# Head-by-head attention weights, and gate and up parts made during the last heads, in an attention and expert block

## Chip, cores and metric

One core of one Trainium2 chip runs the whole program. The metric is the device time of one execution in microseconds (us), the median of several runs. The engines are TensorE (PE), VectorE (DVE), ScalarE (ACT), GpSimd (POOL) and SyncE (SP), which issues most of the transfers.

## The reference, cut to what matters

```python
mod = (silu(c) @ wmod).reshape(8, 6, 1, 256)              # sa, ca, ga, sb, cb, gb
h = layernorm(x) * (1 + ca) + sa                          # x: 8 batches x 256 tokens x 256
q, k, v = h @ Wq.T + bq, h @ Wk.T + bk, h @ Wv.T + bv     # 16 query heads, 4 key heads, D = 128
sq, sk = elu(q) + 1, elu(k) + 1                           # linear attention
attn = (sq @ (sk.T @ v)) / (sq @ sk.sum() + 1e-6)         # per head
x = x + ga * (attn @ Wo.T)
h = layernorm(x) * (1 + cb) + sb
top_w, top_idx = top_k(softmax(h @ router_w.T + bias), 4) # 16 experts, 4 of them for a token
out_e = (silu(h @ gate_e) * (h @ up_e)) @ down_e          # inner size 224
x = x + gb * sum(top_w * out_e[top_idx])
```

## The kernel before

**Precision.** Every product is made of three float32r products: each operand is a high part (a rounded copy, made by ACT, `copy_hi`, L765) and a low part (the operand less its high part, a subtraction on DVE, `split`, L999, or on POOL).

**Attention.** Batches go in four pairs of 512 tokens (`j` = 0 to 3), and each pair in sixteen heads (`h`). All five engines have the same loop over pairs and heads, written out in full, with the instructions of each engine in a fixed order, and semaphores between them. For a head, PE makes Q (`Q(j, h + 2)`, six products of 512 columns), ACT its negative part and exponential (L867, L869), DVE the elu (L1215), ACT its high part `sq_hi`, POOL its low part `sq_lo` (L1515), PE the product with the folded state (`heads_out`, twelve products of 258 columns), and DVE reads the row sums (L1223, L1227) and adds the four chunks to the pair's sum (L1239). In the same head, PE folds one more piece of the state with Wo (`fold`), ACT and DVE split it into parts. The next pair's keys and values are made in the heads of a pair, so in the last pair (`j` = 3) there are none.

**What lies beside the heads.** In the heads of pair `j` the pair `j - 1` goes through its second layernorm and the router: `x1` on POOL (heads 0 and 1), statistics on DVE (heads 2 and 3, `ln2_stats`, `ln2_spread`), the root on POOL (head 4, `ln2_rstd`), normal rows on ACT (heads 5 and 6, `ln2_rows`), rows `h2` on POOL (heads 7 to 10, L1537 and L1539), turns and logits on PE (`TURN_AFTER`, `TURN_FIRST`, `LOGITS_IN`, after heads 6, 8 and 9), choices, one-hot, mask, ranks, shares, gates and slots on DVE (heads 10 to 15). The rows of pair `j - 2` are scattered to their experts in DRAM (`xs_dram`) by POOL, sixteen indirect DMAs for a pair, in heads 2 to 13 (`SENT_AT`, L1557). Pair 2's scatters come after the heads: six, then pair 3's root and h2 rows, then ten.

**Weights of the experts.** SP issues the load of gate and up weights (`gu_raw`, sixteen experts of 448 KB) at the start of pair 3's heads, and of down weights (`dn_raw`) at their end. The high parts `gu_hi` lie where Wq and Wo had been, so ACT makes all sixteen after the last Q and the last fold. Wq and Wo are four tensors (`wq_hi`, `wq_lo`, `wo_hi`, `wo_lo`), filled from sixteen staged pieces in the first pair. The low parts `gu_lo` overwrite `gu_raw` (`gate_up_lo`, DVE): two each in heads 14 and 15, then twelve after the heads, and then `down_lo` for sixteen experts.

**Experts.** Tokens lie in `xs_dram` by expert and are read as 80 tiles of 128 rows. The table of the first 32 tiles is found from pairs 0 to 2 (`full_counted`, `full_found`, `full_copied`), after the heads. SP's first tile load waits for that table, for pair 3's `h2` rows and for all scatters of pairs 0 to 2. PE waits for every `gu_lo` and `dn_lo` (`gw_lo`) before its first tile. Each tile's result is added into DRAM by an indirect DMA of POOL. Pair 3's router steps and its scatters lie between the first 25 tiles.

The waits of ACT and the calls of DVE behind the heads, before:

```python
            act.wait_ge(s["gu_in"], 16 * E)
            wait_filled(act, "fold", j, H // 2 - 1, 1)
            high_parts(gu_hi, gu_raw, 0, E)
...
            gate_up_lo(LO_EARLY + 1, E - 2)
            logits(j)
            choices(j)
            gate_up_lo(E - 2, E)
            down_lo(0, E)
```

## Time and profile before

| what | value |
|---|---|
| median of 3 runs | 694.56 us (693.82 to 699.49) |
| the profiled execution | 692.51 us |
| its span | 690.7 us |
| busy: PE, DVE, ACT, POOL | 576.5, 454.4, 377.1, 390.5 us |
| granted clock of PE, mean | 0.924 |

The span is what the engines' records cover; the execution's time is 1.8 us longer. A share of busy time is a mean over stages: here prologue (to about 80 us), four pairs of heads (to about 400 us), a stretch without tile work, the tiles, and the sum at the end. A timeline row gives start, duration, engine, line, operation, output and inputs, and, in brackets, the idle time ahead of it with what ended it.

### The profile page before, as it was taken

The numbers are of one execution on the slowest core, as the hardware profiler recorded it, in microseconds if no ns is written. First come the engines' busy times: TensorE is split into PE (matmuls) and PEld (weight loads), VectorE is DVE, ScalarE is ACT, GpSimd is POOL, SyncE is SP. The second block draws the span as 40 slices with busy tenths as digits, with TensorE's granted clock in tenths as the row PEclk, the third lists the DMA queues.
The fourth block names the chain that finished last, engine by engine and source line by source line (L and its number), as shares of the span: only waits on it lengthen the run. The fifth ranks groups of instructions, "written<-read, shape, count | busy, mean of one in ns | idle before, by whom it ended". The sixth has DMA issues, their size and how long they took to land.

```text
span 690.7 us, 13448 instructions
## 1 busy us (share of the span) xinstructions
PE 576.5 (83%) x3388; PEld 487.3 (71%) x3389; DVE 454.4 (66%) x1378; ACT 377.1 (55%) x836; POOL 390.5 (57%) x413
## 2 busy tenths in 40 slices
PE   4898999999999999999899603299998999999900
PEld 3486788887787877888788502188877888889900
DVE  3513887678868788587987889567534455555518
ACT  4425776757756566654676676155544555555500
POOL 0324454326444286565668659347887777777720
PEclk9968999999999999999999955599999999999965
DMA  8211210803001021020094570248886767667669
GB/s 250 78 53 61 77 47 3 305 0 78 1 1 62 1 62 34 17 95 34 30 358 160 194 216 24 89 82 146 191 183 113 111 111 108 109 109 120 87 150 369
DMA packets 55895, 74.58 MB, mean 108 GB/s; under 512 B 7001, under 2 KB 43225, under 8 KB 55585
## 3 DMA queue, kind: packets, MB, share of 16 engines
q1 hardware_dynamic: 41248, 54.49, 25.8%
q0 software_dynamic: 14592, 19.44, 17.2%
q8 instruction: 25, 0.41, 0.3%
q14 instruction: 30, 0.24, 0.1%
HBM read 45.80 MB, written 30.49 MB: 110 GB/s over the span
## 4 chain that ended last, share of the span: by engine, by line
PE 50%; DMA 14%; DVE 13%; POOL 9%; issue 7%; ACT 4%; SPq 2%; DVEq 0%; POOLq 0%; ACTq 0%
DMA ys_dram<-y_sb,y_home 10%; PE ps_m L498 6%; PE ps_m L500 6%; PE ps_m L499 6%; PE ps_q L498 3%; PE ps_q L500 3%; PE ps_q L499 3%; PE ps_q L586 3%; POOL xs_dram L1557 3%; PE ps_d L498 3%; PE ps_q L590 2%; PE ps_q L588 2%; PE ps_d L499 2%; PE ps_d L500 2%; DVE wst L1239 2%
## 5 line engine op out<-in xcount | busy, mean ns | idle before, releaser
L1515 POOL TENSOR_TENSOR sq_lo<-qe,sq_hi 128x512 fp32r<-128x512 f32 x64 | 82.3, 1285 | 113.8 <-ACT sq_hi L765 110.5
L1615 POOL DMA_INDIRECT ys_dram<-y_sb,y_home x80 | 124.9, 1561 | 32.0 <-POOL carry_y L1614 16.8
L498 PE MATMUL ps_d<-kvwo,sq_hi 128*128 128x258 f32 x256 | 75.9, 297 | 12.7 <-POOL sq_lo L1515 6.8
L1215 DVE SCALAR_TENSOR_TENSOR qe<-ps_q,bq_sb,qe 128x512 f32<-128x512 f32 x64 | 47.9, 748 | 42.8 <-ACT qe L869 42.1
L1557 POOL DMA_INDIRECT xs_dram<-x_sb,pair_slots x64 | 66.1, 1033 | 16.0 <-issue 14.4
L867 ACT ACTIVATE qe<-ps_q,nbq_sb 128x512 f32<-128x512 f32 x64 | 44.0, 687 | 56.8 <-PE ps_q L590 56.6
L499 PE MATMUL ps_d<-kvwo,sq_hi 128*128 128x258 f32 x256 | 73.0, 285 | 0.0
L500 PE MATMUL ps_d<-kvwo,sq_lo 128*128 128x258 f32 x256 | 72.9, 285 | 0.0
L999 DVE TENSOR_TENSOR xT_lo<-ps_d,xT_hi 128x256 fp32r<-128x256 f32 x80 | 34.0, 425 | 54.0 <-ACT xT_hi L765 53.8
L498 PE MATMUL ps_q<-gu_hi,xT_hi 128*128 x160 | 65.8, 411 | 1.8 <-DVE xT_lo L999 1.7
L990 ACT ACTIVATE y_sb<-ps_m,y_gate 128x256 f32<-128x256 f32 x80 | 38.0, 475 | 53.3 <-DMA ys_dram<-y_sb,y_home 29.5
L498 PEld LDWEIGHTS ps_d<-kvwo,sq_hi 128*128 128x128 f32 x256 | 48.7, 190 | 23.9 <-POOL sq_lo L1515 21.3
L499 PE MATMUL ps_q<-gu_lo,xT_hi 128*128 x160 | 59.0, 369 | 0.0
L500 PE MATMUL ps_q<-gu_hi,xT_lo 128*128 x160 | 59.0, 369 | 0.0
L586 PE MATMUL ps_q<-hT_hi,wq_hi 128*128 128x512 f32 x128 | 54.4, 425 | 0.0
L498 PE MATMUL ps_m<-dn_hi,mT_hi 112*128 x160 | 51.7, 323 | 0.5 <-issue 0.4
L588 PE MATMUL ps_q<-hT_lo,wq_hi 128*128 128x512 f32 x128 | 51.8, 405 | 0.0
L977 ACT ACTIVATE silu<-ps_q 128x224 f32<-128x224 f32 x80 | 28.7, 358 | 42.3 <-PE ps_q L500 42.3
L590 PE MATMUL ps_q<-hT_hi,wq_lo 128*128 128x512 f32 x128 | 51.6, 403 | 0.0
L1239 DVE SCALAR_TENSOR_TENSOR acc<-ps_d,rn,acc 128x256 f32<-128x256 f32 x120 | 49.8, 478 | 1.3 <-DVE rn L1227 0.3
L765 ACT ACTIVATE sq_hi<-qe 128x512 fp32r<-128x512 f32 x64 | 40.2, 628 | 19.1 <-DVE qe L1215 19.0
L1239 DVE SCALAR_TENSOR_TENSOR wst<-ps_d,rn,wst 128x256 f32<-128x256 f32 x120 | 49.8, 478 | 1.1
(236 smaller groups left out, 1711.3 us busy)
## 6 DMA issues: line engine op xcount, KB each, us to landing
xt<-xs_dram SPq DMA_DIRECT2D x80, 136.5 KB
gu_raw<-w_gu SPq DMA_DIRECT2D x16, 448.0 KB
x_sb<-x_in SPq DMA_DIRECT2D x8, 512.0 KB, 3.9
ys_dram<-wst SPq DMA_DIRECT2D x16, 256.0 KB, 4.4
y_all<-ys_dram SPq DMA_DIRECT2D x16, 256.0 KB, 6.2
dn_raw<-w_down SPq DMA_DIRECT2D x2, 1344.0 KB, 10.5
xs_dram<-xs_dram SPq DMA_DIRECT2D x16, 136.5 KB
wst<-wqT SPq DMA_DIRECT2D x8, 256.0 KB, 3.5
```

The source lines that it names most:

```text
L498: pe.matmul(dst, l_hi, r_hi, start=first, stop=False)
L499: pe.matmul(dst, l_hi, r_lo, start=False, stop=False)
L500: return pe.matmul(dst, l_lo, r_hi, start=False, stop=last)
L586: pe.matmul(dst, wq_hi[:, k, hd], hT_hi[j % 2][:, k, :], start=(k == 0), stop=False)
L588: pe.matmul(dst, wq_hi[:, k, hd], hT_lo[j % 2][:, k, :], start=False, stop=False)
L590: last = pe.matmul(dst, wq_lo[:, k, hd], hT_hi[j % 2][:, k, :], start=False, stop=(k == KT - 1))
L867: act.activation(qe[:, g % 2, :], ps_q[:, g % 2, :], ACT.Relu, bias=nbq_sb[:, g % H:g % H + 1], scale=-1.0).then_inc(s["q_neg"], 1)
L1215: dve.scalar_tensor_tensor(qe[:, g % 2, :], ps_q[:, g % 2, :], bq1_sb[:, g % H:g % H + 1], qe[:, g % 2, :], ALU.add, ALU.max).then_inc(s[" ...
L1239: dve.scalar_tensor_tensor(dst, ps_d[:, c, 0:HID], rn[:, r, c:c + 1], dst, ALU.mult, ALU.add).then_inc(s["acc_done"], 1)
L1515: pool.tensor_tensor(sq_lo[:, g % 2, :], qe[:, g % 2, :], sq_hi[:, g % 2, :].bitcast(F32), ALU.subtract).then_inc(s["sq_lo"], 1)
L1557: pool.indirect_dma_start(xs_dram, bass.IndirectOffsetOnAxis(pair_slots[:, c, k:k + 1], 0), rows_of(j)[:, c, :], None).then_inc(s["scatter ...
L1615: pool.indirect_dma_start(ys_dram[(place - 2) % SUMS], bass.IndirectOffsetOnAxis(y_home[:, col:col + 1], 0), y_sb[:, r, :], None, bounds_c ...
```

## The change

Wq and Wo become one tensor `w_heads`, in which everything of a head lies together (4096 bytes of a partition: Wq and Wo, high and low). The pieces of `gu_hi` (3584 bytes for an expert) lie over it from its start, so those of the first heads can be written while later heads are still to come. ACT makes them in the heads 3 to 15 of the last pair (`HI_AT`), DVE eight low parts in heads 4 to 8 and 13 (`LO_AT`), POOL two in heads 11 and 12 (`LO_POOL_AT`), DVE the last six after the heads. The gate and up load counts on four semaphores, of four experts each.

Pair 2's router steps move: statistics, root, normal rows and h2 rows one head sooner; turns and logits one head sooner, ranks two; choices from head 10 to 9, one-hot and mask into 10, shares and gates into 11, counts and slots into 12 (from 11 to 15). `full_counted` and `full_found` come into DVE's heads 14 and 15. POOL's scatters of pair 1 come in heads 2 to 10 and seven of pair 2's in heads 13 to 15; behind the heads come seven, the root, two, and then pair 3's h2 rows. ACT makes ten of the sixteen high parts of down before the normal rows of pair 3, without waiting for its x1; DVE makes ten of down's low parts before pair 3's logits and choices.

```diff
+DN_FREE = 10
...
-            wq_hi, wq_lo = (sb(n, [P, KT, H * D], F32R) for n in ("wq_hi", "wq_lo"))
-            wo_hi, wo_lo = (sb(n, [P, H, HID], F32R) for n in ("wo_hi", "wo_lo"))
+            w_heads = sb("w_heads", [P, H, 2, 2, HID], F32R)
...
-        TURN_AFTER, TURN_FIRST, LOGITS_IN, RANKS_AFTER = 6, 8, 9, 12
+        TURN_AFTER, TURN_FIRST, LOGITS_IN, RANKS_AFTER = ((6, 6, 6, 5), (8, 8, 8, 7), (9, 9, 9, 8), (12, 12, 12, 10))
...
-        def piece_of(n, wq, wo):
+        def piece_of(n, part):
             quad, m = n // 4, n % 4
             if m < 2:
-                return wq[:, m, quad * STAGE:(quad + 1) * STAGE]
-            return wo[:, 4 * quad + 2 * m - 4:4 * quad + 2 * m - 2, :].rearrange("p h n -> p (h n)")
+                return w_heads[:, 4 * quad:4 * quad + 4, 0, part, m * D:(m + 1) * D]
+            return w_heads[:, 4 * quad + 2 * m - 4:4 * quad + 2 * m - 2, 1, part, :]
+
+        def staged(n):
+
+            return wst[:, n % 2, :].rearrange("p (h n) -> p h n", h=4 if n % 4 < 2 else 2)
+
+        LOADED = 4
+        HI_AT = {3: (0, 2), 4: (2, 4), 5: (4, 6), **{h: (h, h + 1) for h in range(6, E)}}
+        LO_AT = {4: (0, 1), 5: (1, 2), 6: (2, 4), 7: (4, 5), 8: (5, 7), 13: (9, 10)}
+        LO_POOL_AT = {11: (7, 8), 12: (8, 9)}
+        LO_LEFT = 10
+        POOL_LOW = 2
+        assert all(e < (min(h, H - 3) + 3) * 4 * HID * 4 // (KT * 2 * FF * 4) for h, (_, e) in HI_AT.items() if h < H - 3)
...
-                    with sp.Fori(0, E) as e:
-                        sp.dma_start(gu_raw[:, bass.ds(e, 1), :, :], w_gu[bass.ds(e, 1), :, :].rearrange("a (k p) n -> p a k n", p=P)
-                                     ).then_inc(s["gu_in"], 16)
+                    for e in range(E):
+                        sp.dma_start(gu_raw[:, e, :, :], w_gu[e].rearrange("(k p) n -> p k n", p=P)).then_inc(s[f"gu_in{e // LOADED}"], 16)
...
-                w_hi, w_lo = (w[:, 2 * hp:2 * hp + 2, :].rearrange("p h n -> p (h n)") for w in (wo_hi, wo_lo))
-                product(dst, kvT_hi[j % 2][:, b, gd], kvT_lo[j % 2][:, b, gd], w_hi, w_lo, True, True).then_inc(s["misc_ready"], 1)
+                w_hi, w_lo = (w_heads[:, 2 * hp:2 * hp + 2, 1, part, :] for part in range(2))
+                product(dst.rearrange("p (h n) -> p h n", h=2), kvT_hi[j % 2][:, b, gd], kvT_lo[j % 2][:, b, gd], w_hi, w_lo, True, True).then_inc(s["misc_ready"], 1)
...
+                    wq_hi, wq_lo = (w_heads[:, h, 0, part, k * D:(k + 1) * D] for part in range(2))
...
-                    if j and h in (5, 6):
-                        ln2_rows(j - 1, 2 * h - 10)
+                    if j and h + (j == PAIRS - 1) in (5, 6):
+                        ln2_rows(j - 1, 2 * (h + (j == PAIRS - 1)) - 10)
                     if j + 2 < PAIRS and h in (8, 9):
                         ln1_rows(j + 2, 2 * h - 16)
                     if j == 0 and h < 8:
                         piece_hi(8 + h)
-                    if j and h == 10:
+                    if j and h + (j == PAIRS - 1) == 10:
                         weights(j - 1)
+                    if j == PAIRS - 1 and h in HI_AT:
+                        first, end = HI_AT[h]
+                        act.wait_ge(s[f"gu_in{(end - 1) // LOADED}"], 16 * LOADED)
+                        act.wait_ge(s["q_ready"], min(g + 3, PAIRS * H))
+                        for e in range(first, end):
+                            copy_hi(gu_hi[:, e, :, :], gu_raw[:, e, :, :]).then_inc(s["gw_hi"], 1)
             j = PAIRS - 1
-            act.wait_ge(s["gu_in"], 16 * E)
-            wait_filled(act, "fold", j, H // 2 - 1, 1)
-            high_parts(gu_hi, gu_raw, 0, E)
+            act.wait_ge(s["d_ready"], H * PAIRS)
+            act.wait_ge(s["slots_made"], j)
+            act.wait_ge(s["dn_in0"], 32)
+            high_parts(dn_hi, dn_raw, 0, DN_FREE)
             ln2_rows(j, 0)
             ln2_rows(j, 2)
-            act.wait_ge(s["d_ready"], H * PAIRS)
-            act.wait_ge(s["slots_made"], j)
-            act.wait_ge(s["x1_made"], CH)
-            act.wait_ge(s["dn_in0"], 32)
-            high_parts(dn_hi, dn_raw, 0, 4)
             turn(j, 0)
             turn(j, 1)
-            high_parts(dn_hi, dn_raw, 4, DN_EARLY)
+            act.wait_ge(s["x1_made"], CH)
+            high_parts(dn_hi, dn_raw, DN_FREE, DN_EARLY)
...
-                if j and h == 2:
+                if j and h + (j == PAIRS - 1) == 2:
                     ln2_stats(i, 0, 2)
-                if j and h == 3:
+                if j and h + (j == PAIRS - 1) == 3:
                     ln2_stats(i, 2, PC)
                     ln2_spread(i)
-                if j and h == 5:
+                if j and h + (j == PAIRS - 1) == 5:
                     ln2_shift(i)
                 if j + 2 < PAIRS and h == 4:
                     ln1_stats(j + 2, 0, 2)
@@ -1196,19 +1209,36 @@
                     ln1_spread(j + 2)
                 if j + 2 < PAIRS and h == 7:
                     ln1_shift(j + 2)
-                if j and h == 10:
-                    choices(i)
-                if j and h == 11:
-                    one_hot(i)
-                if j and h == 12:
-                    chosen(i)
-                if j and h == 13:
-                    counted(i)
-                    shares(i)
-                if j and h == 14:
-                    gates_sent(i)
-                if j and h == 15:
-                    slots(i)
+                if j == PAIRS - 1:
+                    if h == 9:
+                        choices(i)
+                    if h == 10:
+                        one_hot(i)
+                        chosen(i)
+                    if h == 11:
+                        shares(i)
+                        gates_sent(i)
+                    if h == 12:
+                        counted(i)
+                        slots(i)
+                    if h == 14:
+                        full_counted()
+                    if h == 15:
+                        full_found()
...
-                    if j == PAIRS - 1 and h >= H - 2:
-                        gate_up_lo(LO_EARLY // 2 * (h - H + 2), LO_EARLY // 2 * (h - H + 3))
...
+                    if j == PAIRS - 1 and h in LO_AT:
+                        gate_up_lo(*LO_AT[h])
...
             ln2_spread(j)
-            full_counted()
+            full_copied()
+            gate_up_lo(LO_LEFT, LO_LEFT + 1)
             ln2_shift(j)
-            full_found()
-            gate_up_lo(LO_EARLY, LO_EARLY + 1)
-            full_copied()
-            gate_up_lo(LO_EARLY + 1, E - 2)
+            gate_up_lo(LO_LEFT + 1, E)
+            down_lo(0, DN_FREE)
             logits(j)
             choices(j)
-            gate_up_lo(E - 2, E)
-            down_lo(0, E)
+            down_lo(DN_FREE, E)
...
+            SENT_LATE_AT = {2: (1, 0, 2), 3: (1, 2, 2), 4: (1, 4, 2), 5: (1, 6, 2), 6: (1, 8, 1), 7: (1, 9, 1), 8: (1, 10, 1), 9: (1, 11, 2), 10: (1, 13, 3),
+                            13: (2, 0, 2), 14: (2, 2, 3), 15: (2, 5, 2)}
...
-                    if j and h == 4:
+                    if j and h + (j == PAIRS - 1) == 4:
                         ln2_rstd(j - 1)
                     if j + 2 < PAIRS and h == 6:
                         pool.wait_ge(s["xn_ready"], (j + 2) * PC)
                         pool.wait_ge(s["ln1_step"], (j + 3) * (2 * PC + 1))
                         inverse_root(rstd1, s["ln1_rstd"])
-                    if j and 7 <= h < 7 + PC:
-                        h2_made(j - 1, h - 7)
-                    if j >= 2 and h in SENT_AT:
+                    if j and 7 <= h + (j == PAIRS - 1) < 7 + PC:
+                        h2_made(j - 1, h + (j == PAIRS - 1) - 7)
+                    if j == PAIRS - 2 and h in SENT_AT:
                         scatter(j - 2, *SENT_AT[h])
-            scatter(PAIRS - 2, 0, 6)
+                    if j == PAIRS - 1 and h in SENT_LATE_AT:
+                        scatter(*SENT_LATE_AT[h])
+                    if j == PAIRS - 1 and h in LO_POOL_AT:
+                        for e in range(*LO_POOL_AT[h]):
+                            pool.wait_ge(s["gw_hi"], e + 1)
+                            pool.tensor_tensor(gu_lo[:, e, :, :], gu_raw[:, e, :, :], gu_hi[:, e, :, :].bitcast(F32), ALU.subtract
+                                               ).then_inc(s["gw_lo_pool"], 1)
+            scatter(PAIRS - 2, 7, 7)
             ln2_rstd(PAIRS - 1)
+            scatter(PAIRS - 2, 14, 2)
...
-            scatter(PAIRS - 2, 6, 10)
...
```

## Rows read from the trace of the kernel before

**Rows 1.** The page's slices, forty of 17.3 us, busy tenths of PE.

```profile
PE   4898999999999999999899603299998999999900
```

**Rows 2.** Busy us of each engine by window of a head (fifteen rows and sum).

```profile
350.43:353.78 3.35, 3.12 (x20) 2.49 (x19) 3.21 (x10) 2.53 (x6) 2.35 (x3) 1.00 1.04 401
...
393.18:398.32 5.14, 2.95 (x12) 2.65 (x12) 4.92 (x13) 5.03 (x7) 1.27 (x1) 0.64 1.08 339
sum 64.38, PE 55.94 PEld 47.07 DVE 55.30 ACT 43.35 POOL 48.78; mean PE 3.73 PEld 3.14 DVE 3.69 ACT 2.89 POOL 3.25
```

**Rows 3.** The chain of waits, 394 to 447 us: start, us, what.

```profile
394.00 1.27 POOL sq_lo L1515
...
401.54 0.98 POOL carry_g L327
...
437.66 0.96 POOL xs_dram L1557
...
438.92 2.57 DMA xs_dram<-x_sb,pair_slots
...
443.80 2.18 DMA xt<-xs_dram
...
446.71 0.64 PE ps_q L498
```

**Rows 4.** Timeline of DVE, 396 to 441 us.

```profile
396.32 1.09 DVE L999 TENSOR_TENSOR gu_lo<-gu_raw,gu_hi 128x896 fp32r<-128x896 f32 x1
...
403.38 1.43 DVE L1257 TENSOR_TENSOR wst<-wst,ga_rows 128x256 f32<-128x256 f32 x4
...
408.04 0.18 DVE L1045 TENSOR_SCALAR ve<-mv 128x4 f32<-128x4 f32 x1
408.12 0.18 DVE L1356 TENSOR_SCALAR steps<-iota_first 128x16 f32<-128x16 f32 x1
...
409.85 0.42 DVE L1362 TENSOR_REDUCE start<-x_sb 128x16 f32<-128x256 f32 x1
...
412.17 0.16 DVE L1250 SCALAR_TENSOR_TENSOR nmr<-mv,rstd 128x4 f32<-128x4 f32 x1 [1.91 <-POOL rstd L1497]
...
415.29 12.14 DVE L999 TENSOR_TENSOR gu_lo<-gu_raw,gu_hi 128x896 fp32r<-128x896 f32 x9
...
430.78 10.07 DVE L999 TENSOR_TENSOR dn_lo<-dn_raw,dn_hi 112x512 fp32r<-112x512 f32 x16
```

**Rows 5.** Timeline of ACT, heads 4, 5, 6 and 11, and behind the heads.

```profile
349.95 0.63 ACT L765 ACTIVATE sq_hi<-qe 128x512 fp32r<-128x512 f32 x1 [0.77 <-DVE qe L1215]
...
356.94 1.09 ACT L829 ACTIVATE x_sb<-x_sb,nmr,rstd 128x256 f32<-128x256 f32 x2
357.93 0.62 ACT L765 ACTIVATE sq_hi<-qe 128x512 fp32r<-128x512 f32 x1
...
379.80 0.63 ACT L765 ACTIVATE sq_hi<-qe 128x512 fp32r<-128x512 f32 x1 [0.46 <-DVE qe L1215]
...
382.19 0.20 ACT L765 ACTIVATE kvwo<-ks 128x8 fp32r<-128x8 f32 x1
...
393.83 12.69 ACT L765 ACTIVATE gu_hi<-gu_raw  x15
```

**Rows 6.** Windows: transfers in their last two columns, share and GB/s.

```profile
345.00:351.00 6.00, 5.90 (x35) 4.89 (x34) 5.50 (x21) 3.17 (x6) 5.04 (x7) 1.00 0.92 264
351.00:353.00 2.00, 1.77 (x12) 1.30 (x11) 2.00 (x5) 1.84 (x4) 1.95 (x2) 1.00 1.04 395
```

**Rows 7.** POOL's h2 steps: one in a head, the eight of the gap.

```profile
364.29 0.73 POOL L1537 TENSOR_TENSOR x_sb<-x_sb,rows 128x256 f32<-128x256 f32 x1
...
L1539 POOL TENSOR_TENSOR x_sb<-x_sb,rows 128x256 f32<-128x256 f32 x4 | 5.7, 1428 | 0.3
L1537 POOL TENSOR_TENSOR x_sb<-x_sb,rows 128x256 f32<-128x256 f32 x4 | 5.4, 1358 | 1.1 <-ACT x_sb L829 1.1
```

**Rows 8.** Window of PE: busy, granted clock, share and GB/s of transfers.

```profile
394.00:395.00 1.00, 0.00 (x0) 0.81 1.04 375
```

More of the change, by code:

```diff
@@ L257, in adaln_block @@
         STATE_AT = {7: 0, 13: 1}
-        TURN_AFTER, TURN_FIRST, LOGITS_IN, RANKS_AFTER = 6, 8, 9, 12
+        TURN_AFTER, TURN_FIRST, LOGITS_IN, RANKS_AFTER = ((6, 6, 6, 5), (8, 8, 8, 7), (9, 9, 9, 8), (12, 12, 12, 10))
         ROUTES = [("turn", 0), ("turn", 1), ("logits", 0), ("ranks", 0)]
         def jobs_first(j, h):
-            turn = [("turn", j - 1, 1)] if j >= 1 and h == TURN_FIRST else []
+            turn = [("turn", j - 1, 1)] if j >= 1 and h == TURN_FIRST[j] else []
             return turn + ([(PREPARED_FIRST[h][0], j + 1, PREPARED_FIRST[h][1])] if j + 1 < PAIRS and h in PREPARED_FIRST else [])
@@ L269, in job_within @@
                 return [("ks", j + 1, STATE_AT[h])]
-            return [("logits", j - 1, 0)] if j >= 1 and h == LOGITS_IN else []
+            return [("logits", j - 1, 0)] if j >= 1 and h == LOGITS_IN[j] else []
         def jobs_after(j, h):
             states = [("kvT", j + 1, STATE_AT[h])] if j + 1 < PAIRS and h in STATE_AT else []
-            routes = [("turn", j - 1, 0)] if j >= 1 and h == TURN_AFTER else [("ranks", j - 1, 0)] if j >= 1 and h == RANKS_AFTER else []
+            routes = [("turn", j - 1, 0)] if j >= 1 and h == TURN_AFTER[j] else [("ranks", j - 1, 0)] if j >= 1 and h == RANKS_AFTER[j] else []
             return states + fold_at(j, h) + routes
@@ L1198, in aside @@
                     ln1_shift(j + 2)
-                if j and h == 10:
-                    choices(i)
-                if j and h == 11:
-                    one_hot(i)
-                if j and h == 12:
-                    chosen(i)
-                if j and h == 13:
-                    counted(i)
-                    shares(i)
-                if j and h == 14:
-                    gates_sent(i)
-                if j and h == 15:
-                    slots(i)
+                if j == PAIRS - 1:
[14 more added lines that the diff above has]
+                        full_found()
+                elif j:
+                    if h == 10:
+                        choices(i)
+                    if h == 11:
+                        one_hot(i)
+                    if h == 12:
+                        chosen(i)
+                    if h == 13:
+                        counted(i)
+                        shares(i)
+                    if h == 14:
+                        gates_sent(i)
+                    if h == 15:
+                        slots(i)
             def elu(g):
@@ L1310, in _ @@
                     elu(1)
-            for j in range(PAIRS):
-                for h in range(H):
-                    g = j * H + h
-                    heads_out(j, h)
-                    aside(j, h)
-                    for job in jobs_first(j, h):
-                        run(*job)
-                    if g + 2 < PAIRS * H:
-                        elu(g + 2)
-                    if j + 1 < PAIRS and h < KT:
-                        T_lo(j + 1, h)
-                    for job in job_within(j, h) + jobs_after(j, h):
-                        run(*job)
-                    if j == PAIRS - 1 and h >= H - 2:
-                        gate_up_lo(LO_EARLY // 2 * (h - H + 2), LO_EARLY // 2 * (h - H + 3))
             steps_done = [0]
@@ L1371, in full_found @@
                 dve.scalar_tensor_tensor(found[:, 0:1], tile[:], float(P), first_of[:], ALU.mult, ALU.add).then_inc(s["found_made"], 1)
+            for j in range(PAIRS):
+                for h in range(H):
+                    g = j * H + h
+                    heads_out(j, h)
+                    aside(j, h)
+                    for job in jobs_first(j, h):
+                        run(*job)
+                    if g + 2 < PAIRS * H:
+                        elu(g + 2)
+                    if j + 1 < PAIRS and h < KT:
+                        T_lo(j + 1, h)
+                    for job in job_within(j, h) + jobs_after(j, h):
+                        run(*job)
+                    if j == PAIRS - 1 and h in LO_AT:
+                        gate_up_lo(*LO_AT[h])
             def full_copied():
```

18 lines of the change are left out of this document (8 added, 10 removed).

## Prediction

> **What bounds the kernel now.** I read the page's slices first: TensorE (PE) is nine tenths busy in most of them and empty in one block, about 395 to 445 us [rows 1]. The chain of waits says what that block is. After the last head GpSimd (POOL) waits until 401.54 us for the third pair's slots, then sends its sixteen scatters with the fourth pair's rows between them; the last one's landing (438.92 + 2.57) and the first tile's load (443.80 + 2.18) release the first gate matmul at 446.71 us [rows 3]. VectorE (DVE) is hardly better: last x1 at 403.38, a wait for POOL's root at 412.17, nine low parts of gate and up from 415.29, sixteen of down from 430.78, done at 440.85 [rows 4]. So the gap has two chains, 4 to 5 us apart, and shortening it needs both. Ahead of it lie the heads of the last pair. I cut them into fifteen windows, each from DVE's first read of a head's sums (its L1223) to the next one's; I write R(h) for that read. They last 3.37, 4.26, 4.27, 4.59, 3.35, 3.98, 3.96, 4.40, 4.48, 5.18, 4.51, 3.97, 4.94, 3.98 and 5.14 us (fifteen rows, two and the sum shown), together 64.38, with DVE busy 55.30 of them, PE 55.94, ScalarE (ACT) 43.35, POOL 48.78 [rows 2]. Tile work moved in here finds no empty engine: this decides the case.
>
> **A yardstick for the heads.** Take each window as the largest load of any engine, and at least 3.9 us, the time in which a head goes round ACT, DVE, ACT, POOL and PE. DVE's own load is 3.35 (head 4 has nothing else) [rows 2] plus what is put aside; PE's is 3.5, or 4.5 with a turn and 5.2 with the logits; ACT's is 2.5 (379.80 to 382.19 + 0.1), plus 1.0 for two normal rows (356.94 to 357.93) and 0.9 for a turn [rows 5]; POOL's is 1.3 plus 1.3 per scatter and 1.5 per h2 chunk. For before this gives 3.4, 4.4, 4.4, 4.6, 3.9, 3.9, 4.5, 3.9, 4.5, 5.2, 4.55, 4.0, 4.9, 3.9, 5.1 = 65.2 against 64.38 (the 4.9 of head 12 is taken from its window: PE waits there for the mask). It errs upwards by one part in eighty.
>
> **Part 1, high parts on ACT in heads 3 to 15.** Sixteen copies of 0.85 us (12.69 for fifteen) leave the gap, where they hid beside DVE, and two go into each of heads 3, 4 and 5, one into each later head. Head 3 first waits for four experts. ACT is done with head 3 at 349.2 us (349.95 less a wait of 0.77 [rows 5]), and the load is issued from 344.12. The DMA engines moved 1.6 MB from 345 to 351 us, and 0.40 MB per us after that; 1.84 MB are there at 351.6 if everything were this load, and by 353.7 with the gate rows and scatters taken out [rows 6]. I take 352.5. Queued behind that wait on ACT are the high part of head 5's queries, head 6's two activations and a fold; POOL, PE and DVE wait for the first. Head 5's high part then comes at 352.5 + 1.7 = 354.2 instead of 349.95; head 6's 2.5 + 1.0 + 1.7 = 5.2 later, at 359.4; head 7's 2.5 + 0.9 + 1.0 + 1.7 = 6.1 later, at 365.5 instead of 357.93. So R(7) moves by **+7.6** (6.7 to 8.8 by the two ends of the landing).
>
> **Part 2, low parts and routing steps in the heads.** Eight low parts of 1.0 us (1.09 with overlap, [rows 4]) go onto DVE in heads 4 to 8 and 13, two onto POOL in heads 11 and 12 (896 columns at POOL's 1.28 us for 512 are 2.2 us, beside a load of 1.3: hidden, and if not at most +0.6). Slots come before the last head (0.95), the count of the table into head 14 (408.12 to 410.27: 2.15 [rows 4]), and two low parts (2.0) leave it. From R(7) on, the largest loads are: head 7, 4.5 (PE's turn; DVE 4.35); 8, 5.55 (DVE: two low parts and the logits' sum); 9, 4.6 (DVE, choices); 10, 5.6 (PE: the ranks wait for a mask made 0.65 later behind its head than before, 4.94 + 0.65); 11, 5.35 (DVE: shares 0.9, gates 1.1; POOL's three scatters of head 10 give 5.5 at most); 12, 4.8; 13, 3.9; 14, 4.2. Sum 38.5 against 36.6 before (398.32 - 361.72): **+1.9**. R(15) moves by +9.5, to 407.8, and R(14) by +10.4, to 403.6, head 14 being 0.9 shorter. The bounds: DVE gains 8.1 + 2.15 + 0.95 - 2.0 = 9.2 us of work in these windows and has 64.38 - 55.30 = 9.1 idle, so the stretch is 0 if all idle time can be filled; it is over 17 if each low part also holds POOL up (rival B).
>
> **Part 3, the gap.** POOL: the last query low part ended 2.1 after R(14) (394.00 + 1.27 against 393.18), so at 405.7. Behind it are now twelve of pair 2's scatters, 1.26 apart [rows 3] with three carries of 0.35: 16.2, to 421.9, and no wait for slots, which saves 6.2. The root follows, 1.1, to 423.0. DVE had finished x1 and its statistics by about 416 (403.38 to 408.22 is 4.8 [rows 4]; it starts at 407.8 + 2.1 + 1.6 for the table) and one low part, and now stands still behind the root: **that wait is what is late next**. It is 2.0 us long in the trace [rows 4] and becomes 5 to 6. Behind it on DVE: nmr, five low parts (three at 1.0 beside POOL's last two scatters, two at 1.4 beside the h2 rows: 5.8), ten of down at 0.63 to 0.8 (8.0), logits and choices 1.4, six more of down 3.8: 423.3 + 19.0 = 442.3. POOL's h2 rows take 11.1 to 11.4 as before (5.7 + 5.4 [rows 7]), begin behind the scatters at 425.9 and end near 437.3; the tile's load (+2.4) is hidden under DVE. ACT's ten early down copies (5.4) need down's load while DVE waits until 423; it is issued as early behind the heads as before, so hidden, and +1 at the worst. With PE's next transposes (0.7) and the product's start, the first gate matmul is at **443.5** instead of 446.7: **-3**.
>
> **Part 4, at nothing.** The head by head layout changes addresses, not sizes; PE's weight loads stay 128 columns wide. The sixteen staged copies write four or two pieces each; ACT's strided fold copy took 0.58 for 512 columns against 0.63 for a plain one, so below 0.1 us each, and 1 us at most for the prologue. The table is made 3.7 us (2.15 + 1.6) sooner than DVE needs it; the tile loop's instructions and sends keep their places, so I move the 244 us behind the first gate matmul as a block (its last scatters to DRAM can differ by a microsecond or two either way). Loads in sixteen written-out issues instead of a loop: -0.5 to +0.5, since the loop already kept the DMA engines full [rows 6].
>
> **Sum.** 690.7 - 3 = 687.7 span; 692.51 - 3 = 689.5 for the profiled execution. It lies 2 us under the median of 694.56, so the forecast there is **691.5**.
>
> **A rule against the change.** POOL's h2 step on 256 columns takes 0.73 us in the heads and 1.36 to 1.43 on the mean in the gap while DVE makes low parts from two SBUF inputs [rows 7]. The Trainium skill, page SBUF — State Buffer, section Who interferes with whom, says why: "A DVE instruction with two SBUF inputs contends with a GpSimd instruction that reads SBUF", and whichever begins first holds the shared port for its whole instruction. By that rule, the trace agrees, each low part in a head can hold back the query's low part, which lies on the path.
>
> **Rivals.** *A, the heads absorb it.* For it: DVE's 9.1 us idle, ACT's 21. If the high parts fill ACT's waits for queries and the load lands early, the stretch is 4, and everything behind it 5.5 sooner: 691.5 - 5.5 = **686**; at no stretch 682. Against it: ACT's 5.2 and 6.1 in a row, and a yardstick that fits before. *B, the port.* Each of the eight low parts on DVE delays a query low part by up to 1.0; that is up to +8 on the heads, a stretch of 17.5 and **699.5**, slower. It decides once more than three of eight hit the path. Against it: POOL's low part must fall into DVE's last microsecond of the head, though the tail work grows little. *C, the clock.* PE will stand for about 5 us behind ACT's wait in head 3. It stood 3.5 us before 395.33, and the granted clock of 394 to 395 us was 0.81, then 0.5 (1.2 GHz) [rows 8]. One head at that level costs PE 7.0 instead of 3.5; against ACT's 5.2 and 6.1 that is +1 to +3: **693.5**, inside no change. *D, nothing moves*, since scatters, not weights, end the gap [rows 3]: they are sent earlier too, so only if the heads stretch just as far: **694.5**.
>
> **How the numbers follow.** Forecast 0.45, C 0.12, D 0.05, A 0.27, B 0.11. One per cent, about what a measurement of this kernel tells from no change, is 7 us: under 687.6 is faster, over 701.5 slower. A lies just on the faster side (0.27 and a little of the forecast's own spread); B's 699.5 is short of slower by the bound, and only its worst end with C passes it. Faster 0.29, same 0.63, slower 0.08. The range reaches to A's middle and B's price: 683 to 700.
>
> **What would show it.** Right: the fifteen windows sum to 72 to 75; ACT waits 3 to 4 us ahead of the first gu_hi; PE's clock dips near 354; after the last head POOL sends twelve scatters in a row and DVE waits 5 us for the root; the first gate matmul is at 441 to 446. Wrong in my favour: heads under 69 us. Wrong against me: sq_lo instructions of 1.5 us and more in heads 4 to 8, or more than 244 us from the first gate matmul to the end of the span.

## Result: slower, and outside the range

Against the kernel before on the same chip, the changed kernel took 703.13 us (701.73 to 705.99, four runs) against 694.19 us: a ratio of 1.0137, interval 1.0103 to 1.0170. The forecast was 691.5 and its range ended at 700. The profiled execution took 703.03 us, with a span of 701.2. Ratios here and below are of executions in the usual, fast state; one execution each of x6_routing and x9_all, and one of the kernel before, were in a slower one and are left out of them. Two lines of its page, to be read beside [rows 1]: PE's busy tenths, and the clock granted to it, in slices of 17.5 us.

```profile
PE   4898999999999999999957661299898999999900
...
PEclk9977999999999999999979895589999999999955
```

The block without tile work, the digits 0, 3 and 2 of before (24th to 26th), is now 1 and 2 (25th and 26th). In its place the 21st and 22nd slices, in the last pair's heads, fell from 9 to 5 and 7, and the clock's line has a 7 and an 8 there (21st and 23rd). So the gap became shorter and the heads longer. With R(h) as in the prediction, and all times in us from the span's start:

| stretch | before | after | difference |
|---|---|---|---|
| span's start to R(0) of the last pair | 333.94 | 333.20 | -0.7 |
| fifteen windows, R(0) to R(15) | 64.38 | 87.11 | **+22.7** |
| R(15) to the first gate matmul | 48.30 | 35.56 | **-12.7** |
| first to last gate matmul | 206.05 | 207.02 | +1.0 |
| last gate matmul to the end | 38.01 | 38.29 | +0.3 |
| span | 690.68 | 701.19 | +10.5 |

The fifteen windows of the pairs ahead sum to 81.64, 85.56 and 85.64 (before 81.63, 85.59, 85.72): the layout by heads costs nothing there. All windows are read from one profiled execution of each kernel.

The windows that grew most, cut as in [rows 2] (start and end, us, busy time with count for PE, PEld, DVE, ACT and POOL, granted clock, the transfers' share and GB/s):

```profile
349.17:362.64 13.47, 4.87 (x22) 4.19 (x21) 4.41 (x11) 6.66 (x11) 5.23 (x6) 0.69 1.05 403
362.64:368.61 5.97, 5.97 (x31) 5.04 (x31) 4.26 (x9) 4.23 (x10) 3.45 (x5) 0.84 0.98 378
368.61:375.72 7.11, 4.31 (x27) 3.58 (x26) 5.46 (x11) 6.55 (x12) 4.42 (x5) 1.00 0.02 8
...
380.37:388.39 8.02, 6.73 (x43) 5.72 (x41) 6.49 (x13) 5.16 (x10) 7.38 (x9) 1.00 0.09 35
...
392.86:399.78 6.92, 3.69 (x26) 3.31 (x25) 4.55 (x17) 3.63 (x7) 5.67 (x7) 0.67 0.49 170
...
405.11:411.12 6.01, 4.04 (x19) 3.45 (x18) 5.74 (x19) 3.81 (x7) 3.32 (x2) 0.81 0.01 3
411.12:416.11 4.99, 3.33 (x18) 2.75 (x16) 3.66 (x10) 3.18 (x6) 3.54 (x5) 0.88 0.31 77
...
sum 87.12, PE 60.84 PEld 51.29 DVE 66.90 ACT 51.57 POOL 61.12; mean PE 4.06 PEld 3.42 DVE 4.46 ACT 3.44 POOL 4.07
```

DVE did 66.90 us of work in them, 11.6 more than before, and stood idle for 20.2; before it was idle for 9.1. The work went in, and idle time came with it. The first long window (head 4) has its cause on ACT. Timeline of ACT (idle time ahead of a row, and its releaser, in brackets), to be read beside the first row of [rows 5]:

```profile
348.26 0.20 ACT L775 ACTIVATE kvwo<-ks 128x8 fp32r<-128x8 f32 x1
355.95 1.79 ACT L775 ACTIVATE gu_hi<-gu_raw 128x896 fp32r<-128x896 f32 x2 [7.49 <-DMA gu_raw<-w_gu]
...
362.64 0.61 ACT L775 ACTIVATE sq_hi<-qe 128x512 fp32r<-128x512 f32 x1
364.96 0.69 ACT L877 ACTIVATE qe<-ps_q,nbq_sb 128x512 f32<-128x512 f32 x1 [1.71 <-PE ps_q L599]
```

ACT was free at 348.46 and waited 7.49 us for four experts; the forecast was 3.3. POOL, PE and DVE waited behind it, 7.5, 8.6 and 8.2 us. PE's windows beside it (columns as above), read beside [rows 8]:

```profile
353.00:355.00 2.00, 0.00 (x0) 0.00 (x0) 0.00 (x0) 0.00 (x0) 0.00 (x0) 0.82 1.04 407
355.00:357.00 2.00, 0.00 (x0) 0.00 (x0) 0.00 (x0) 1.05 (x2) 0.00 (x0) 0.50 1.05 404
...
363.00:365.00 2.00, 2.00 (x8) 1.53 (x6) 1.75 (x5) 0.29 (x2) 1.52 (x3) 0.62 1.05 409
```

```profile
359.66 0.58 PE L507 MATMUL ps_d<-kvwo,sq_hi 128*128 128x258 f32 x1 [8.60 <-POOL sq_lo L1543]
```

The granted clock fell to 0.50 (1.2 GHz) from about 354.3 us on, while PE stood, and PE, at work again from 359.66, had it until 364.5: ACT's 1.71 above is a wait for a PE at that level (in x11_warm30 below, where the clock stays at 1.00, ACT doesn't wait there).

The later windows have other causes. First three rows of the list of waits in 333 to 420.3 us (us in total, times, longest), then DVE's and POOL's timelines in head 8:

```profile
PE ps_m L649 <- DVE mask L1160: 3.2, 1, 3.2
PE ps_d L507 <- DVE wst L1269: 2.4, 1, 2.4
PE ps_m L507 <- DVE cum L1184: 2.0, 1, 2.0
```

```profile
385.29 3.18 DVE L1012 TENSOR_TENSOR gu_lo<-gu_raw,gu_hi 128x896 fp32r<-128x896 f32 x2
...
385.89 1.62 POOL L1543 TENSOR_TENSOR sq_lo<-qe,sq_hi 128x512 fp32r<-128x512 f32 x1 [0.24 <-ACT sq_hi L775]
387.48 1.57 POOL L1565 TENSOR_TENSOR x_sb<-x_sb,rows 128x256 f32<-128x256 f32 x1
```

In head 8 (8.02 us) DVE's two low parts took 3.18 (2.28 for the two of head 6; the forecast had 2.0), with POOL's subtractions beside them, and DVE's read of the head's sums stood behind them; PE then waited 2.4 for a buffer. In head 10 PE waits for the mask, in head 12 for DVE to read the ranks out of their bank.

The gap shrank as forecast. The chain of waits, read beside [rows 3], and DVE's wait, beside [rows 4]:

```profile
432.28 0.96 POOL xs_dram L1588
433.24 0.03 issue
433.27 1.05 POOL rstd L1525
...
434.34 0.16 DVE nmr L1280
434.51 5.56 DVE gu_lo L1012 x5
440.06 9.55 DVE dn_lo L1012 x10
...
456.23 0.37 PE ps_q L507
```

```profile
434.34 0.16 DVE L1280 SCALAR_TENSOR_TENSOR nmr<-mv,rstd 128x4 f32<-128x4 f32 x1 [4.46 <-POOL rstd L1525]
```

Twelve scatters in a row, the root's start 12.95 behind R(15), DVE 4.5 us idle for it, and DVE last: 35.56 from R(15) to the first gate matmul (455.88; the chain's last row above is a little later), where the forecast had 443.5 - 407.8 = 35.7.

### The profile page after: what moved, and what is told of

It is laid out like the page before. It is cut to its first block, busy times and chain, and to the rows that moved or that the text cites. A ratio compares the mean times of both kernels' runs of the same rounds, so it can differ in the third digit from the quotient of the medians.

```text
span 701.2 us, 13348 instructions
## 1 busy us (share of the span) xinstructions
PE 582.6 (83%) x3388; PEld 492.6 (70%) x3389; DVE 455.8 (65%) x1376; ACT 377.4 (54%) x836; POOL 394.4 (56%) x417
## 4 chain that ended last, share of the span: by engine, by line
PE 47%; DMA 15%; DVE 15%; issue 8%; POOL 7%; ACT 5%; SPq 2%; DVEq 0%; POOLq 0%; ACTq 0%
DMA ys_dram<-y_sb,y_home 11%; PE ps_m L507 6%; PE ps_m L509 5%; PE ps_m L508 5%; PE ps_q L595 3%; PE ps_d L507 3%; PE ps_d L508 3%; PE ps_q L599 3%; PE ps_d L509 3%; PE ps_q L597 3%; PE ps_q L507 3%; PE ps_q L509 2%; PE ps_q L508 2%; POOL xs_dram L1588 2%; PE ps_d L741 2%
## 5 line engine op out<-in xcount | busy, mean ns | idle before, releaser
L1653 POOL DMA_INDIRECT ys_dram<-y_sb,y_home x80 | 125.1, 1563 | 30.3 <-POOL carry_y L1652 15.1
L507 PE MATMUL ps_d<-kvwo,sq_hi 128*128 128x258 f32 x256 | 77.3, 302 | 25.1 <-POOL sq_lo L1543 20.0
L507 PEld LDWEIGHTS ps_d<-kvwo,sq_hi 128*128 128x128 f32 x256 | 49.9, 195 | 36.0 <-POOL sq_lo L1543 30.7
L508 PE MATMUL ps_d<-kvwo,sq_hi 128*128 128x258 f32 x256 | 74.3, 290 | 0.0
L595 PE MATMUL ps_q<-hT_hi,w_heads 128*128 128x512 f32 x128 | 55.7, 435 | 0.0
L597 PE MATMUL ps_q<-hT_lo,w_heads 128*128 128x512 f32 x128 | 52.9, 413 | 0.0
L599 PE MATMUL ps_q<-hT_hi,w_heads 128*128 128x512 f32 x128 | 52.5, 410 | 0.0
L508 PEld LDWEIGHTS ps_d<-kvwo,sq_hi 128*128 128x128 f32 x256 | 50.5, 197 | 1.5
```

The lines of the kernel that those rows point to most:

```text
L507: pe.matmul(dst, l_hi, r_hi, start=first, stop=False)
L508: pe.matmul(dst, l_hi, r_lo, start=False, stop=False)
L595: pe.matmul(dst, wq_hi, hT_hi[j % 2][:, k, :], start=(k == 0), stop=False)
L597: pe.matmul(dst, wq_hi, hT_lo[j % 2][:, k, :], start=False, stop=False)
L599: last = pe.matmul(dst, wq_lo, hT_hi[j % 2][:, k, :], start=False, stop=(k == KT - 1))
L1653: pool.indirect_dma_start(ys_dram[(place - 2) % SUMS], bass.IndirectOffsetOnAxis(y_home[:, col:col + 1], 0), y_sb[:, r, :], None, bounds_c ...
```

## Experiments

What has to be explained is +22.7 us in the heads. Three causes stood against each other: the wait for the load with the clock behind it, the work itself (routing steps, and the high and low parts, whether by their sum or because they come in twos, as bursts), and the port that DVE and POOL share. "Behind" is R(15) to the first gate matmul; the ratio is always against the kernel before on the same chip.

How far one execution's windows can be trusted: x8_fill has the same code in the heads as x1_early, and its heads sum to 77.99 where x1's sum to 77.52. Single windows of heads 10 to 13 differ more: head 10 took 5.63 in x1, 5.82 in x3_pairs, 6.35 in x11_warm30 and 6.91 in the change, all with the same code there. And in the profiled executions of x7, x11 and x13 one window of the third pair is 3.2 us longer (its granted clock is lower there), which lies ahead of R(0): sums in the last pair are compared below, not whole spans.

**x1_early: the load ahead of the store of x1.** The same sixteen issues stand before pair 2's store and gate rows in SP's order, with a wait for the last split that reads what the load overwrites.

```diff
             for j in range(1, PAIRS):
+                if j == PAIRS - 1:
+                    sp.wait_ge(s["q_ready"], H * j)
+                    sp.wait_ge(s["misc_ready"], place["ks", j, 1] + 1)
+                    sp.wait_ge(s["kvT_lo"], 2 * j + 2)
+                    for e in range(E):
+                        sp.dma_start(gu_raw[:, e, :, :], w_gu[e].rearrange("(k p) n -> p k n", p=P)).then_inc(s[f"gu_in{e // LOADED}"], 16)
                 store_x1(j - 1)
```

> The changed kernel with the gate and up load issued as soon as the last pair's keys, values and queries of pair 2 are done, ahead of the store of x1, some ten us sooner; all else as in the change. Theory W (the wait for the load in head 3, and the low clock behind it, make the stretch): ACT doesn't wait in head 3, the window of head 4 falls from 13.5 to about 5.5 us, the clock doesn't fall near 354 us, the heads sum to 74 to 77 us instead of 87.1, and the kernel takes 691 to 694 us. Theory L (the load of the parts put into the heads makes it): the parts then come in one head or another, the heads still sum to 81 or more and the kernel stays above 697.

694.94 us, ratio 0.9984 (0.995 to 1.0018). Heads 77.52, behind 35.6. The load is issued from 324.58, ACT doesn't wait for it, and the clock stays full there (its one dip in the heads is 400.0 to 403.4):

```profile
349.23 1.79 ACT L775 ACTIVATE gu_hi<-gu_raw 128x896 fp32r<-128x896 f32 x2
```

The windows of heads 4 to 6 fall from 26.55 to 17.12. So the wait and what hung on it cost 9.6 us of the 22.7 (87.11 - 77.52), and the other 13.1 are something else.

**x2_early_ranks: x1 with PE's ranks product after head 11 instead of 10** (`RANKS_AFTER` 10 to 11 for the last pair).

> As the run with the early load, and pair 2's ranks on PE after head 11 instead of 10. In the changed kernel PE waits 3.2 us for the mask in head 10 and 2.0 us for the ranks' bank in head 12. Theory M (these two waits cost their length): 3 to 5 us less than with the early load alone, and no low clock near 395 us. Rival: DVE is the bound in heads 9 to 12, PE's waits only mirror it, and nothing changes beyond 1 us.

694.17 us, 0.9988 (0.9965 to 1.0012), not told apart from x1. Heads 76.30, behind 36.9: the window of head 10 went from 5.63 to 4.79, head 11 from 6.45 to 7.33, head 13 from 4.99 to 3.70. The order of the ranks is worth 1.2 us in the heads here, and the stretch behind them is 1.3 longer, so that nothing is left of it at the first gate matmul. Head 11, where POOL makes a low part, took back a part of what its neighbours gave (see x9_all).

**x3_pairs: a semaphore for every two experts** (`LOADED` 4 to 2, eight semaphores), so that ACT waits for two experts where the change waits for four.

> The changed kernel with a semaphore for every two experts' loads (eight instead of four), so that ACT waits in head 3 for experts 0 and 1 alone. If the sixteen transfers land in the order of issue, these two are there some 4 us before the fourth, ACT's wait in head 3 falls from 7.5 us to 2 or 3 and the time by 5 us or more. If the transfers in flight share the DMA engines, the wait stays above 5 us and the time within 3 us of the changed kernel.

698.8 us (two runs), 1.0081 (1.005 to 1.0112). Heads 82.66, behind 35.6. ACT waits 3.87 and starts at 352.15:

```profile
352.15 1.79 ACT L775 ACTIVATE gu_hi<-gu_raw 128x896 fp32r<-128x896 f32 x2 [3.87 <-DMA gu_raw<-w_gu]
```

The 3.87 lie between what the two cases in the expectation gave (2 to 3, and over 5). With 3.6 us less of waiting, heads 4 to 6 are 4.3 shorter (22.27); with the other 3.9 gone in x1, 5.2 more. Each us of ACT's wait costs the heads 1.2 to 1.3, the clock's part included. (x3_each, with a semaphore for every expert, gave no result.)

**x5_nolow: no low part in the heads**; `LO_AT` and `LO_POOL_AT` empty, all sixteen behind.

> The changed kernel with no low part of gate and up in the heads: all sixteen are made by DVE behind them. The wait for the load stays. Theory W: heads sum to about 80 us (the low parts in heads 6 and 8 gave the 3 to 4 us), the part behind the heads grows by 10 low parts, 11 to 14 us: the time is 8 us above the changed kernel, 711. Theory L with the port (rival B): the heads fall by 12 us or more, and the time is at most 2 us above.

708.96 us, 1.0173 (1.0115 to 1.0231). Heads 82.81, 4.3 less than after; behind 46.0, 10.5 more. Window of head 8: 8.02 to 4.99. By the profile the ten low parts in the heads gain 6.2 us even as the change places them, while the intervals of the two kernels' ratios overlap; heads 4 and 6 stay long (12.77 and 7.60).

**x6_routing: only the routing steps, the scatters and the table are moved**; no high or low parts in the heads (`HI_AT`, `LO_AT`, `LO_POOL_AT` empty; ACT's sixteen copies behind).

> The changed kernel without its parts in the heads: all high and low parts of gate and up behind the heads, as in the kernel before; the router steps, the table and the scatters stay moved. No wait for the load in head 3. If the moved routing is cheap, the heads sum to 65 to 69 us (before 64.4), so that the parts and the wait cost the rest of the 87.1; the part behind the heads is then bound by DVE's thirty-two low parts, 45 to 50 us. Time 694 to 700. If the routing steps themselves stretch the heads (mask, ranks' bank, scatters), they sum to 72 or more.

696.1 us, 1.0038 (1.0006 to 1.007). Heads 69.55, +5.2 over before; heads 10, 11 and 12 are 6.20, 5.34 and 6.11. Behind 46.0. This splits the heads: +5.2 for the routing moves (with the scatters and the table), +8.0 for the parts (x1's 77.52 less 69.55), +9.6 for the late load. Of the 8.0, heads 6 and 8, with two low parts each, have 2.2 and 2.9.

**x7_spread: x1 with one high part in a head from head 2 on (two in heads 13 and 14), one low part in each of heads 3 to 8 and 13.**

```diff
-        HI_AT = {3: (0, 2), 4: (2, 4), 5: (4, 6), **{h: (h, h + 1) for h in range(6, E)}}
-        LO_AT = {4: (0, 1), 5: (1, 2), 6: (2, 4), 7: (4, 5), 8: (5, 7), 13: (9, 10)}
+        HI_AT = {**{h: (h - 2, h - 1) for h in range(2, 13)}, 13: (11, 13), 14: (13, 15), 15: (15, 16)}
+        LO_AT = {**{h: (h - 3, h - 2) for h in range(3, 9)}, 13: (8, 9)}
```

> Load early as before in this series, and one high part per head from head 2, one low part per head on DVE in heads 3 to 8 and 13, never two; seven low parts are left behind the heads instead of six. If it is bursts that stretch the heads (two high parts with rows and a turn on ACT, two low parts on DVE), the windows of heads 6 and 8 fall from 7.1 and 8.0 us to 5 to 5.5, the heads sum to 71 to 73, and the time is 3 to 5 us below the run with the early load alone. If it is the total load, the heads sum to 76 or more and the time is the same or 1 us higher.

692.06 us, 0.9984 (0.9958 to 1.0011). Heads 75.06, 2.5 less than x1: head 6 goes from 7.10 to 5.28 and head 8 from 8.03 to 5.93, while heads 10 to 12 stay long, 6.30, 6.32 and 6.38. Behind 36.6, 1.0 more, as one more low part is made there. The ratio is x1's: the 1.5 us that are left, where 3 to 5 were expected, can't be seen in it.

**x8_fill: x1 with four low parts before the wait for the root, not one.**

> Load early, and DVE makes four low parts instead of one while it waits for POOL's root behind the heads. With the early load alone it stands still there for 3.5 us or more. Its low parts then end 3 us sooner. If DVE's low parts alone end the gap, the first gate matmul comes 3 us sooner; POOL's h2 rows and the first tile's load come next, so that 1 to 3 us are left. If POOL's chain ends it, nothing changes.

692.3 us, 0.9984 (0.9955 to 1.0013). Behind 33.7, 1.9 less than x1. DVE's wait was real, but filling it is worth less than its 4.46 us: the root came 0.7 later behind R(15), DVE still waited 2.20 for it, and the ten low parts of down took 10.58 instead of 9.63.

**x9_all: x1, the spread, four low parts before the root and the ranks after head 11.**

> The four edits together: load early, one high and at most one low part per head, ranks after head 11, four low parts ahead of the root's wait. If they add, heads of 73 to 75 us and 2 us less behind them than with the early load alone: 689 to 691 us, 0.5 per cent below the kernel before. If the two chains behind the heads (POOL's scatters and h2 rows, DVE's low parts) are balanced already, 692 as with each alone.

691.3 us, 0.9923 (0.989 to 0.9956): the first version whose interval lies below the kernel before. Heads 72.88, behind 36.0: the fill's 1.9 less there is taken back by the low part more (1.0) and the later ranks (1.3). Its longest window is head 11, 7.86. DVE's and POOL's timelines there:

```profile
388.50 2.72 DVE L1163 COPY x_sb<-home 128x4 f32<-128x4 f32 x1
...
396.70 1.50 DVE L1187 TENSOR_TENSOR vf<-vf,pos 128x256 f32<-128x256 f32 x1
...
389.07 2.12 POOL L1635 TENSOR_TENSOR gu_lo<-gu_raw,gu_hi 128x896 fp32r<-128x896 f32 x1
...
395.80 2.12 POOL L1635 TENSOR_TENSOR gu_lo<-gu_raw,gu_hi 128x896 fp32r<-128x896 f32 x1
```

A copy of four columns, 0.16 us in the changed kernel, takes 2.72 and ends with POOL's low part (391.2 us both); it had begun beside POOL's subtraction for a query and stood through both.

**x10_warm and x11_warm30: the change with products of the identity on PE in head 4,** 56 and 30 of them, into a bank that nobody reads, so that PE works while ACT waits. They add work and leave everything else.

```diff
+                    if j == PAIRS - 1 and h == 4:
+                        pe.wait_ge(s["acc_done"], PC * (j * H + h + 1))
+                        for n in range(30):
+                            pe.matmul(ps_d[:, 0, 384:512], ident[:], ident[:], start=True, stop=True)
```

> The changed kernel, its wait for the load in head 3 left as it is, and 56 products of the identity with itself (128 columns, into columns of ps_d that nothing reads, result thrown away) on PE in head 4, where PE otherwise stands 8.6 us. They add nothing to the result. If the low clock behind the wait has a price of its own, the clock now stays at 2.4 GHz near 355 us, the windows of heads 4 to 6 lose 2 to 4 us of their 26.6 and the time falls by as much below the changed kernel. If ACT alone sets the pace there, the clock stays up and the windows stay the same within 1 us.

709.46 us, 1.0192 (1.0153 to 1.0231). The clock stayed at 1.00, but the products took 12.8 us (0.228 each) and ended at 364.4, after ACT's part: head 4 became 16.44. That says nothing on the clock's price, so the second kernel has fewer.

> As the run with 56 products, but with 30: there the 56 took 12.8 us, 0.228 each, and ended 6 us after the head's low part was there, so that they stood in the way. Thirty take 6.8 us and end at about the time when PE gets its next work. The clock stays up behind the wait. If the low clock has a price of its own, the windows of heads 4 to 6, 26.6 us in the changed kernel, sum to 23 to 24.5, and the time falls 2 to 3 us below the changed kernel's 703; if ACT alone sets the pace, they stay at 26 to 27 and the time too. What the low parts, the high parts and the load do is left as it is.

702.63 us, 1.0119 (1.0055 to 1.0183). Now the products end in time, and the windows (columns as above) show full clock:

```profile
355.00:357.00 2.00, 2.00 (x18) 2.00 (x19) 0.00 (x0) 0.00 (x0) 0.00 (x0) 1.00 1.05 396
357.00:363.00 6.00, 5.52 (x49) 5.33 (x48) 0.79 (x2) 4.33 (x8) 1.82 (x3) 1.00 1.05 404
```

Heads 4 to 6 take 23.86 against 26.55. The load landed 21.9 us behind R(0) here and 22.75 in the changed kernel, so 0.85 of the 2.7 is that; by this estimate the low clock cost about 1.8 of the 9.6, and the wait itself the rest. In the execution's time that is too little to tell from the change.

**x12_nopool: x9 without POOL's two low parts,** so seven low parts in the heads, all on DVE, and nine behind them, six before the root instead of four.

```diff
-        LO_POOL_AT = {11: (6, 7), 12: (7, 8)}
+        LO_POOL_AT = {}
-            gate_up_lo(LO_LEFT, LO_LEFT + 4)
+            gate_up_lo(LO_LEFT, LO_LEFT + 6)
```

> As the run with the four edits together, but no low part on POOL: DVE makes all sixteen, seven in the heads and nine behind them, six of these while it waits for POOL's root. In that run two of POOL's low parts (2.1 us each) held DVE: a copy of four columns took 2.72 us instead of 0.17, a product 1.50 instead of 0.42. Theory P (the shared port): the windows of heads 11 and 12 lose 3 us or more of their 13.6, the part behind the heads stays within 1 us of 36.0, and the time is 2 to 3 us lower, 688 to 689. If POOL's low parts were hidden there, as my prediction had it, the heads stay and the time rises by up to 2.

685.67 us (six runs, 684.73 to 691.62), 0.9896 (0.9841 to 0.995): **faster than both kernels**. DVE's same two instructions, with POOL's subtraction beside the first, and two windows, the heads and behind them:

```profile
386.96 0.63 DVE L1162 COPY x_sb<-home 128x4 f32<-128x4 f32 x1
...
393.09 0.42 DVE L1186 TENSOR_TENSOR vf<-vf,pos 128x256 f32<-128x256 f32 x1
...
386.29 1.27 POOL L1542 TENSOR_TENSOR sq_lo<-qe,sq_hi 128x512 fp32r<-128x512 f32 x1
```

```profile
333.58:403.32 69.74, 55.77 (x334) 45.70 (x332) 63.46 (x189) 51.30 (x94) 56.52 (x63) 1.00 0.44 151
403.32:440.10 36.78, 7.67 (x32) 5.89 (x33) 33.10 (x79) 13.10 (x26) 25.68 (x25) 0.50 0.42 137
```

The copy again ends with POOL's subtraction (387.6), but now there is only one to wait out. Heads 11 and 12 go from 7.86 and 5.73 to 5.79 and 4.65, the heads from 72.88 to 69.74, and behind costs 0.8. The intervals of x9 and x12 overlap, so the times alone don't tell the two apart. Of the 4.8 us between the two spans (688.9 and 684.1), 2.4 lie in the heads and behind them, and the rest ahead of R(0) and in the tiles, where the two have the same code.

**x13_dve_only: the change with POOL's two low parts made by DVE behind the heads.**

> The changed kernel, with the wait for the load, and only POOL's two low parts taken out of heads 11 and 12; DVE makes them behind the heads. Theory P: heads 2 to 3.5 us below 87.1, the part behind them 2.2 us above 35.6, so that the time stays within 1.5 us of the changed kernel. If they were hidden in the heads: heads 87, time 705.

705.23 us, 1.0155 (1.009 to 1.0221). Heads 86.57, and since its load landed 0.3 us sooner behind R(0), only about 0.2 of the 0.5 is this edit's; behind 37.6, 2.0 more. Heads 10 to 13 sum to 23.1 against 23.3. That is what was expected if POOL's two parts had been hidden. DVE's L1187 took 1.77 us beside POOL's second low part in the change and 0.42 here, and the heads are hardly shorter for it; the copy takes 0.16 us in both. The edit that saves 3.1 us of the heads in x9's order saves next to nothing in the change's: the same instruction on POOL costs by what it happens to stand beside.

## Why the prediction was wrong

**What held.** *Part 3*: 35.56 against 35.7 behind R(15), the twelve scatters, the root's wait (4.5 against 5 to 6) and DVE as the last chain. The close number is in part luck: DVE had the root 1.5 us sooner behind R(15) than worked out, as the scatters began and ended earlier, and took 20.3 us from there on instead of 19.0, the ten low parts of down 9.6 instead of 8.0. The eight h2 steps took 8.7 us instead of 11.1 to 11.4 [rows 7], which changed nothing, since DVE ended later. *Part 4*: nothing in the pairs ahead. From the first gate matmul to the end it was 245.3 us instead of 244.1, so the sign "more than 244" came, at 1.3 us.

**Step that failed first, Part 1: when four experts land, and so how long ACT waits.** R(7) moved by +14.0 instead of +7.6. The landing was put at 352.5, with 353.7 as its end, and was 355.95. The bound took all that the transfers moved, less a few other rows, as the first four experts' own. From 343.13 to 355.95 the engines moved 4.3 MB, and 1.84 of it were those four. The row of issues (count, KB each, median us to landing) over 343 to 362 us shows why:

```profile
gu_raw<-w_gu SPq DMA_DIRECT2D x16, 448.0 KB, 9.3
```

At 0.40 MB per us one load of 448 KB by itself would take 1.1 us; the median load took 9.3, so some eight shared the engines, and pair 2's store (512 KB) and gate rows (256 KB) stood ahead of them. x3_pairs agrees: its first two experts landed 9.2 us after the first issue, four in the change 12.8. The Trainium skill, page DMA: Bandwidth & Descriptors, section Issuing engines are not separate DMA queues, says that transfers from all issuers "interleave with each other" on the same sixteen engines. The trace agrees: the gate rows, issued at 342.52, took 5.8 us to land, beside the loads issued from 343.13. Of the 6.4 us missed, 3.4 is the landing, 1.4 the larger part of ACT's 1.71 behind a slowed PE, and 1.6 DVE's two low parts of head 6 in one piece, which stood before R(7): 373.5 to 375.8, and R(7) is 375.72.

**Step that failed second, Part 2: windows as the largest load.** Forecast +1.9 from R(7) to R(15), measured 44.60 - 36.60 = +8.0. By window:

| head | 7 | 8 | 9 | 10 | 11 | 12 | 13 | 14 |
|---|---|---|---|---|---|---|---|---|
| forecast | 4.5 | 5.55 | 4.6 | 5.6 | 5.35 | 4.8 | 3.9 | 4.2 |
| after | 4.65 | 8.02 | 4.47 | 6.92 | 5.33 | 6.01 | 4.99 | 4.21 |
| x6_routing | 4.48 | 5.16 | 4.48 | 6.20 | 5.34 | 6.11 | 3.89 | 4.27 |
| x12_nopool | 4.97 | 5.91 | 4.48 | 4.73 | 5.79 | 4.65 | 3.70 | 4.27 |

Four windows hold the miss. Head 8 is a burst: two low parts stretched to 3.18 stand ahead of the head's own read, on its round trip. Heads 10 and 12 are routing (x6 has them too), a mask and a bank that PE waits for, which I had priced at 0.65 and nothing. Head 13 is 3.89 without parts (x6), and 3.70 with them when the ranks come one head later. The yardstick counts how much work an engine has in a window, and not whether it lies ahead of the instruction that the round trip needs. It had been tried only on the kernel before, whose windows its own figures came from.

x12 shows what another order of the same kind of work costs. Its heads are only 0.2 us above x6's (69.74 and 69.55), but its ranks also come a head later. So take the windows in two blocks:

| heads | x6_routing | x1_early | x7_spread | x12_nopool |
|---|---|---|---|---|
| 3 to 8 | 27.0 | 33.5 | 30.0 | 29.9 |
| 9 to 14 | 30.3 | 31.8 | 32.9 | 27.6 |

In heads 3 to 8, sixteen parts, some in twos, cost 6.5 us (x1), and twelve, one of a kind in a head, cost 2.9 (x12): about 0.4 and 0.24 us for a part. What the parts cost in heads 9 to 14 is open, as x6 with the later ranks was not run. On the way from x1 to x12 the later ranks alone gave 1.2 of the 7.8 us and the spread alone 2.5, the two together (x9) 1.0 more than their sum, and taking POOL's two parts out 3.1.

**The rivals.** *A* (the heads absorb) was wrong for the change as written, yet is near what x12 does, with a stretch of 5.4 us (A had 4) and DVE 63.46 of 69.74 busy. *B* (the port) had the right mechanism, but looked for it on POOL, and there it came once: the queries' low parts took 1.26 to 1.31, but for one at 1.62 in head 8 (1.28 in x6) and the last at 1.38; an h2 step of head 8 took 1.57 instead of 0.74. DVE was held more: 3.18 for two low parts, 1.77 for L1187 that takes 0.42 in x12, and in x9's order 2.72 for four columns. Part 2's "hidden" for POOL's two low parts held for the change as written (x13: about 0.2 us) and not in x9's order (3.1), since what counts is whom they hold. By the Trainium skill, page SBUF — State Buffer, section Who interferes with whom, a DVE copy can, in a mode that uses two ports, also take the pair of ports shared with GpSimd, and the one that issues first keeps it "for the whole instruction". x9's rows agree in that the copy ends when POOL's 2.12 us do. They show one thing more: the copy, begun at 388.50, was still held by a subtraction that POOL began after it, at 389.07. *C* (the clock) came about, at about 1.8 us, inside its +1 to +3, but PE stood 8.6 us where it was worked out with 5. *D* was wrong: both sides moved far.

**What stays open.** Of x6's +5.2, PE's waits for mask and bank are seen, but not separated to the end (in x2 the later ranks take 1.2 off the heads). The +1.0 of the tile loop was not looked into. Whether x12's remaining wait for the root, 2.20 us, would be worth filling with parts of down wasn't tried.

## What to carry to other kernels

Work moved under a chain of round trips is priced by where it stands in each engine's order, not by the idle time of the stretch: one piece per round cost about 0.24 us a piece here, pieces in twos about 0.4, although each took about 1 us of an engine. A wait put in the middle of that chain for one of many large loads should be priced by that load's landing while its neighbours share the engines, and the simplest cure is to issue the load earlier: here 18.5 us earlier took 9.6 us off the heads. An engine that shares a port isn't free because it is idle: ask which short instruction of the other would be held, and whether that one lies on the path. The same two pieces on GpSimd cost 3.1 us in one order and about 0.2 in another.
